# Two of DVE's three copies a tile of the transposed exponentials on ACT, and a new interleaving of the second stretch

**Trace summary.** How to read it: one execution, slowest core, us unless ns; L and a number is a source line. 1 busy time by engine, 2 the same in 40 slices (tenths; PEclk the granted TensorE clock), 3 DMA queues, 4 the chain that set the end, 5 groups by cost and what they waited for, 6 DMA issues and landing times. The chain is left out here.

```text
span 1412.0 us, 33973 instructions
## 1 busy us (share of the span) xinstructions
PE 1268.7 (90%) x11501; PEld 894.2 (63%) x11501; DVE 975.7 (69%) x2708; ACT 574.7 (41%) x1675; POOL 545.0 (39%) x721
## 2 busy tenths in 40 slices
PE   7999999999999679989998998997757999999946
PEld 4666666666666456666666666665536777777725
DVE  3766666666666446888788888877645777777737
ACT  3445444544454156656556566654200111111140
POOL 1110111011100102556555655565524777767730
PEclk9999999999999789999999999999778999999968
DMA  8532322423230000111121111111369889999758
GB/s 257 159 119 81 114 74 68 133 69 118 68 103 33 30 16 20 52 52 59 64 70 52 55 59 52 55 49 50 107 186 262 239 258 278 266 290 267 227 206 363
DMA packets 122571, 179.39 MB, mean 127 GB/s; under 512 B 23029, under 2 KB 90260, under 8 KB 120480
## 3 DMA queue, kind: packets, MB, share of 16 engines
q1 hardware_dynamic: 50992, 84.84, 19.5%
q10 hardware_dynamic: 55280, 57.73, 13.4%
q0 software_dynamic: 16128, 34.67, 7.0%
HBM read 184.59 MB, written 78.25 MB: 186 GB/s over the span
## 5 line engine op out<-in xcount | busy, mean ns | idle before, releaser
L1002 POOL DMA_INDIRECT y_d<-y,xg x208 | 205.2, 986 | 119.0 <-DVE y L998 70.6
L722 POOL DMA_INDIRECT xs_d<-xw,slot_id x128 | 133.2, 1041 | 36.8 <-issue 31.1
L971 ACT ACTIVATE ex<-bank 128x512 f32<-128x512 f32 x52 | 31.1, 598 | 280.4 <-PE bank L966 171.3
L421 ACT ACTIVATE ex<-bank,nmC 128x256 f32<-128x256 f32 x256 | 119.9, 491 | 8.7 <-DVE nmC L415 8.1
L955 DVE COPY ex<-bank 128x512 f32<-128x512 f32 x104 | 67.3, 687 | 72.8 <-PE bank L951 43.5
L434 PE MATMUL bank<-ident,ex 128*128 128x128 f32 x512 | 80.8, 282 | 27.5 <-DVE pTC L440 13.4
L434 PEld LDWEIGHTS bank<-ident,ex 128*128 128x128 f32 x512 | 57.2, 142 | 74.4 <-issue 31.0
L415 DVE TENSOR_REDUCE nmC<-bank 128x2 f32<-128x512 f32 x128 | 82.0, 684 | 7.8 <-PE bank L406 7.8
L998 DVE COPY y<-bank 128x512 f32<-128x512 f32 x104 | 71.8, 691 | 19.6 <-PE bank L992 15.6
L951 PE MATMUL bank<-ident,xg 128*128 128x128 f32 x416 | 59.2, 287 | 19.6 <-DMA xg<-xs_d 19.6
L1598 POOL COPY recxB<-recB 128x128 f32<-128x128 f32 x32 | 8.4, 292 | 177.1 <-DVE recB L1593 177.1
(11 more groups left out here) (386 smaller groups left out, 3345.7 us busy)
## 6 DMA issues: line engine op xcount, KB each, us to landing
xs_d<-zeros ACTq DMA_DIRECT2D x16, 1768.0 KB, 7.2
pTC<-in_wexp SPq DMA_DIRECT2D x104, 256.0 KB
xg<-xs_d ACTq DMA_DIRECT2D x312, 68.0 KB
cT<-in_ctx SPq DMA_DIRECT2D x32, 512.0 KB, 3.7
wh<-in_wexp SPq DMA_DIRECT2D x52, 256.0 KB
cT<-in_wexp SPq DMA_DIRECT2D x52, 256.0 KB
kTC<-in_wexp SPq DMA_DIRECT2D x52, 256.0 KB
vvC<-in_wexp SPq DMA_DIRECT2D x52, 256.0 KB
```

Source lines behind the costliest of these rows:

```text
L421: last = act.activation(ex[:, u, 256 * b:256 * b + 256], bank[hp][:, 256 * b:256 * b + 256], ACT.Exp, bias=nm[:, u, b:b + 1], accum_out=su ...
L722: pool.indirect_dma_start(out=xs_d, out_offset=bass.IndirectOffsetOnAxis(ap=slot_id[z][:, k:k + 1], axis=0), in_=xw[z][:, k, :], in_offset ...
L1002: pool.indirect_dma_start(out=y_d, out_offset=bass.IndirectOffsetOnAxis(ap=who, axis=0), in_=y[:, n, g, :], in_offset=None, bounds_check=l ...
```

**Timings so far.**

- time, median of 3 (all): 1413.94 us (1413.94, 1410.7, 1417.48)
- span of the profiled execution: 1412.0 us
- PE busy in the span: 1268.7 us, 90%
- DVE busy: 975.7 us, 69%
- ACT busy: 574.7 us, 41%
- POOL busy: 545.0 us, 39%
- PE / DVE / ACT busy in 500 to 600 us: 90.38 / 70.34 / 63.36 us
- the same in 900 to 1000 us: 83.75 / 80.38 / 50.37 us
- the same in 1000 to 1100 us: 71.33 / 51.68 / 16.31 us

**Task.**

```python
x = x + L0_xattn(layernorm(x), ctx, mask, ...)      # 8 heads of 64, 256 keys
x = x + L0_attn(layernorm(x), ...)                  # 16 heads of 16
x = x + L0_ffn(layernorm(x), ...)                   # ternary weight
x = x + L1_xattn(layernorm(x), ctx, ...)            # 16 heads of 16, 256 keys of width 192
x = x + L1_attn(layernorm(x), ...)                  # gated linear unit with relu(q k^T)^2
x = x + L1_ffn(layernorm(x), ...)                   # 160 experts, top 8, and a shared expert

# L1_xattn, the block whose copies are moved:
q = x @ Wq.T + bq;  k = context @ Wk.T + bk;  v = context @ Wv.T + bv
attn = jax.nn.softmax(jnp.einsum('bihd,bjhd->bhij', q, k) * 0.25, axis=-1)
out = jnp.einsum('bhij,bjhd->bihd', attn, v).reshape(B, NQ, 256) @ Wo.T + bo
```

**Modification.** The copy of group u from its bank to pT is on DVE for u = 6 alone; before it was on DVE for u = 2, 4 and 6. The mixing of the values waits for a count of ACT that now covers all groups but 6. The points of all stages move into two tables, one for each stretch, with the running maximum written out. ORDER1, of the first stretch, has the points of before (start plus yield). ORDER2, of the second, has new ones, for the softmax groups, the other stages, and the pieces after the last tile (order_pages and the shared expert's common_in, common_turn, common_up, common_down, common_out).

```diff
+PERIOD1, PERIOD2 = 34.25, 59.06
+ORDER2 = {
+    "keys_values": (-42.97, 143.67, 151.25, 161.85, 162.60, 166.38, 166.39, 173.20, 177.37, 180.02),
+    "stage_c": (114.52, 117.55, 127.77, 129.67, 132.32, 132.70, 137.62, 139.13, 139.89, 142.92, 147.84),
+    "scores0": (180.40,),
+    "softmax2": (181.53, 186.46, 213.71, 216.36),
+    "softmax1": (180.78, 184.94, 191.00, 197.81),
+    "softmax0": (179.26, 184.56, 204.63, 209.93),
+    "softmax3": (182.29, 193.65, 201.22, 208.41),
+    "mix": (189.48, 212.96, 220.53, 223.94, 227.72, 229.61, 231.51, 231.89, 238.70),
+    "softmax4": (196.30, 199.71, 218.26, 219.01),
+    "scores1": (192.51,),
+    "softmax5": (197.43, 205.38, 207.28, 212.20),
+    "softmax7": (200.84, 209.55, 214.85, 224.69),
+    "softmax6": (205.76, 217.12, 222.04, 228.10),
+    "stage_e": (236.81, 253.84, 259.14, 262.55, 270.12, 271.64, 274.29, 275.80, 276.56, 276.94, 278.45, 278.83, 279.21, 281.86, 282.62, 283.37, 284.13, 286.40, 287.92, 288.30, 290.19, 292.84, 293.97, 295.11, 303.44),
+    "stage_f": (300.79, 301.55, 302.30, 304.20, 305.71, 307.23, 311.01, 316.69, 320.48, 322.37, 332.59, 339.41, 343.95, 346.60, 352.28, 376.51, 377.64, 388.62, 391.27, 410.58),
+    "count_pages": (333.73,),
+    "common_in": (963.70, 1108.32, 1171.92, 1185.18, 1357.43, 1441.86, 1506.98, 1604.65),
...
+    "common_out": (1199.18, 1316.55, 1327.15, 1449.43, 1463.44, 1477.83, 1636.08, 1782.97),
+}
...
-        at = next(first[3], None)
-        if at is None:
+        if next(first[3], due) is due:
             due.remove(first)
         else:
-            first[0] = max(first[0], first[2] + at)
+            first[4] += 1
+            first[0] = max(first[0], first[2] + first[5][first[4]])
...
         def softmax(i, u):
-            yield (161.78, 161.28, 161.07, 163.97, 168.75, 169.00, 192.86, 170.02)[u]
+            yield
...
-            yield (163.54, 163.20, 162.31, 166.80, 175.29, 179.64, 199.05, 188.63)[u]
+            yield
...
-            yield (187.67, 162.00, 194.66, 169.27, 200.15, 189.54, 205.24, 196.98)[u]
+            yield
...
-            yield (196.45, 168.22, 195.16, 182.33, 203.51, 197.43, 207.47, 203.11)[u]
-            eng, en, copy = (act, "act", act.copy) if u % 2 or u == 0 else (dve, "dve", dve.tensor_copy)
+            yield
+            eng, en, copy = (dve, "dve", dve.tensor_copy) if u == 6 else (act, "act", act.copy)
...
             D.wait(pe, "pT6e", i)
-            D.wait(pe, "pT7e", i)
+            D.wait(pe, ("pT0e", "pT1e", "pT2e", "pT3e", "pT4e", "pT5e", "pT7e"), i)
...
-        parts = [(1223.50, order_pages()), (1177.75, common_in()), (1194.64, common_turn()), (1198.21, common_up()), (1203.73, common_down()), (1223.50, common_out())]
+        parts = [(0.0, p.__name__, p()) for p in (order_pages, common_in, common_turn, common_up, common_down, common_out)]
...
-            parts += [(i * period + 24.00, scores(i, m)) for m in range(2)] + [(i * period + 24.00, softmax(i, u)) for u in range(8)]
+            at = i * PERIOD2
+            parts += [(at, f"scores{m}", scores(i, m)) for m in range(2)] + [(at, f"softmax{u}", softmax(i, u)) for u in range(8)]
...
-            parts += [(i * period - 15.00, stage_c(i)), (i * period + 24.00, mix(i)), (i * period + 46.00, stage_e(i)), (i * period + 64.00, stage_f(i)), (i * period + 64.00, count_pages(i))]
-        weave(parts)
+            parts += [(at, p.__name__, p(i)) for p in (stage_c, mix, stage_e, stage_f, count_pages)]
+        weave(parts, ORDER2)
```

More of the change, by code:

```diff
@@ L41 @@
 NEG = -3.4028234663852886e38
+PERIOD1, PERIOD2 = 34.25, 59.06
+ORDER1 = {
+    "keys": (-179.44, 50.12, 57.47, 64.10, 64.10),
+    "rotate": (-134.77, 93.21, 93.21, 93.21),
+    "queries": (39.27, 39.81, 52.47, 53.15, 56.16, 62.15, 62.42, 62.85),
+    "keys_out": (63.68, 66.21, 66.21, 67.03),
+    "attend": (67.71, 68.96),
+    "unit0": (67.91, 70.37, 71.64, 75.08),
+    "unit1": (68.20, 73.86, 73.86, 77.62),
+    "unit2": (69.17, 75.16, 76.48, 84.52),
+    "unit3": (69.45, 75.48, 78.62, 81.62),
+    "values": (70.44, 74.91, 75.96, 75.96),
+    "values_out": (75.86, 80.20, 80.20, 81.25),
+    "gather": (89.20, 89.20, 90.79, 90.79, 90.79, 93.81, 93.81),
+    "latent": (96.00, 100.32, 100.39, 100.98, 102.68, 103.23, 107.16, 107.16, 108.74, 108.74, 108.74),
+    "half0": (109.23, 109.45, 112.22, 112.22, 119.22, 119.22, 121.38),
+    "clearing": (110.00, 140.00, 170.00, 200.00, 230.00, 260.00, 290.00, 320.00, 350.00, 380.00, 410.00, 440.00, 470.00, 500.00, 530.00, 560.00),
+    "half1": (110.67, 114.91, 115.23, 117.98, 120.28, 120.28, 121.59),
+    "project": (121.08, 123.71, 123.77, 124.31, 125.16, 127.87, 127.87, 127.87, 127.87, 128.77),
+    "prepare": (126.53, 128.99, 128.99, 132.93, 135.39, 135.39),
+    "keys_values": (473.87, 612.86, 625.56, 636.44, 637.80, 637.80, 641.51, 643.45, 648.65, 650.75),
+}
@@ new lines @@
+ORDER2 = {
[16 more added lines that the diff above has]
+    "common_in": (963.70, 1108.32, 1171.92, 1185.18, 1357.43, 1441.86, 1506.98, 1604.65),
+    "order_pages": (1289.67, 1305.95, 1428.23, 1450.95, 1555.44, 1588.75, 1761.77),
+    "common_turn": (1123.84, 1140.50, 1153.75, 1198.05, 1293.83, 1305.19, 1328.28, 1356.68),
+    "common_up": (1135.58, 1151.48, 1276.42, 1326.01, 1338.13, 1352.13, 1481.23, 1489.18),
+    "common_down": (1189.72, 1215.84, 1371.44, 1418.39, 1491.45, 1532.34, 1620.55, 1625.48),
+    "common_out": (1199.18, 1316.55, 1327.15, 1449.43, 1463.44, 1477.83, 1636.08, 1782.97),
+}
@@ L157, in wait, with weave @@
             eng.wait_ge(self.sem[e], i * self.per[e] + k)
-def weave(parts):
+def weave(parts, order):
     due = []
-    for start, part in parts:
-        due.append([start + next(part), len(due), start, part])
+    for start, name, part in parts:
+        next(part)
+        due.append([start + order[name][0], len(due), start, part, 0, order[name]])
     while due:
@@ L334, in stage_c @@
             z = i % 2
-            yield 131.54
+            yield
             C.wait(pe, "qx", i - 1)
@@ L349, in stage_c @@
             C.done(i, "pe", last, "yc")
-            yield 143.99
+            yield
             C.wait(dve, "yc", i)
@@ L356, in stage_c @@
             mean_var(C, i, stC, x3[:, :], "var")
-            yield 145.18
+            yield
             C.wait(pool, "var", i)
             C.done(i, "pool", power(stC), "rstd")
-            yield 146.27
+            yield
             C.wait(dve, "rstd", i)
@@ L384, in stage_c @@
             C.done(i, "pe", last, "q")
-            yield 160.29
+            yield
             C.wait(act, "q", i)
@@ L395, in scores @@
             z = i % 2
-            yield (155.05, 168.93)[m]
+            yield
             if m == 0:
@@ L476, in mix @@
             D.done(i, "pe", last, "pv")
-            yield 210.32
+            yield
             D.wait(act, "recT", i)
@@ L490, in mix @@
             D.done(i, "dve", last, "ot")
-            yield 210.82
+            yield
             D.wait(pe, "ot", i)
@@ L499, in stage_e @@
             z = j % 2
-            yield 196.97
+            yield
             D.wait(dve, "yp", j)
@@ L538, in stage_e @@
             E.done(j, "pe", last, "qk")
-            yield 233.39
+            yield
             for c in range(2):
@@ L542, in stage_e @@
             E.done(j, "pe", last, "h")
-            yield 235.02
+            yield
             E.wait(act, "qk", j)
@@ L565, in stage_e @@
             E.done(j, "pe", last, "g")
-            yield 235.46
+            yield
             E.wait(act, "u", j)
@@ L619, in stage_e @@
             mean_var(E, j, stE, X[:, j, :], "varf")
-            yield 249.89
+            yield
             E.wait(pool, "varf", j)
             E.done(j, "pool", power(stE), "rstdf")
-            yield 252.75
+            yield
             E.wait(dve, "rstdf", j)
@@ L648, in stage_f @@
             z = j % 2
-            yield 238.29
+            yield
             E.wait(pe, "xf", j)
@@ L1262, in keys @@
             z = i % 2
-            yield -179.44
+            yield
             K.wait(sp, "v3", i - 2)
@@ L1329, in queries @@
             z = i % 2
-            yield 39.27
+            yield
             if i == 0:
@@ L1340, in queries @@
             mean_var(Q, i, stA, X[:, i, :], "var")
-            yield 39.81
+            yield
             Q.wait(pool, "var", i)
             Q.done(i, "pool", power(stA), "rstd")
-            yield 52.47
+            yield
             Q.wait(dve, "rstd", i)
@@ L1374, in queries @@
             Q.done(i, "pe", last, "q")
-            yield 62.85
+            yield
             Q.wait(act, "q", i)
@@ L1434, in gather @@
             z = i % 2
-            yield 89.20
+            yield
             A.wait(dve, ("e0", "e1", "e2", "e3"), i)
             A.done(i, "dve", dve.reciprocal(rec[:, :], sums[:, :]), "rec")
-            yield 89.20
+            yield
             for j in range(2, 4):
@@ L1449, in gather @@
             A.done(i, "pe", last, "pv")
-            yield 90.79
```

(28 more changed lines are left out.)

217 lines of the change are left out of this document (108 added, 109 removed).

**Effect.** The edit saved 1.6% of the run time.

| | before | after |
|---|---|---|
| time, median of 4 | 1415.71 us | 1389.84 us |
| span of the profiled execution | 1412.0 us | 1386.6 us |
| PE busy, 600 to 900 us | 272.22 us | 287.46 us |
| first tile's norm on DVE starts (us from the start) | 521.4 | 522.3 |
| last tile's norm on DVE starts | 981.6 | 962.1 |

The ratio of the times is 0.9837, 95% interval 0.9805 to 0.987: 1.6% faster, 25.9 us between the medians, where 9 were forecast. Of the span's 25.4 us the steady second stretch gave 15 x 1.36 = 20.4, the last tile's routing 3.0, the experts 2.9; 0.9 was lost ahead of the first norm.

A forecast was written before the change was run, and what follows sets the result against it. TensorE was taken to bound the steady second stretch, so only its idle time could be won. From 1414 us, 8 came off for the moved copies and 1 for the last tile's routing: 1405 us, range 1392 to 1419.

The forecast's parts named there:

- the part of the sum that pointed there: Second stretch: moving two of three copies from DVE to ACT was to take 8 us off the time.
- the part that the forecast had put at nothing: Second stretch: the new interleaving may win or lose some of 17.5 us per 300; no gain was counted.
- TensorE as the bound: Steady second stretch: TensorE, busy 90.8 and 90.6 us of 100, sets the pace; only about 9 in 100 can be won.
- The wait for DVE's copies: Before the exponentials' transposes: 10.3 us in 300 ended with DVE's copy holding the bank; 16 us for 16 tiles, half returning.
- the ceiling of the split: Most that moving the two copies alone could win: 16 us of idle before the transposes, over 16 tiles.
- The interleaving counted as nothing: Second stretch: the new order may win or lose some of 17.5 us per 300; nothing entered the sum.
- the other 17.5 us in 300: Second stretch: TensorE's idle time outside the 10.3 us charged to DVE's copies, of 27.8 us in 300.
- DVE's load: Second stretch: DVE falls from about 84% to 80%, ACT rises from 61% to 65%; neither overtakes TensorE.
- The way to the other side: ACT's queue with seven copies delays scores and transposes 0.5 us more a tile than gained: 1422 us; slower by over 0.5%: 0.18.
- The tail: Last tile's routing: shared expert's work brought forward into idle engines, but on a serial chain; 1 us counted.

**Why the direction was right and the size wrong.**

**Main cause.** The kernel became 1.6% faster (ratio 0.9837, 1389.8 us against 1415.7; 1405 were forecast, from 1414) because the two halves of the change work only together. Moving the two copies with the old order gave 0.9967; the new order with the old copies gave 0.9993, no difference; both gave 0.9837. In 300 us of the steady second stretch TensorE stood idle for 27.8 us before, 22.8 with the split alone, 25.7 with the new order alone, and 12.5 with both, and a tile of 128 rows went from 30.68 to 30.35, 30.87 and 29.32 us. The direction came out right, but the part of the sum that pointed there gave only 0.3% by itself; that the time fell by over 0.5% is owed to the part that the forecast had put at nothing, and so to luck.

**TensorE as the bound: right.** The forecast said that only TensorE's idle time, 27.8 us in 300, could be won. Its work a tile hardly moved (272.2 us over 300/30.68 = 9.78 tiles is 27.8 us, after it 287.5 over 10.23 is 28.1), and what was won is idle time, from 2.8 to 1.2 us a tile.

**The wait for DVE's copies: found rightly, priced with the wrong rule.** The forecast took the 10.3 us in 300 that TensorE waited, ahead of transposes, for DVE's copies to free a bank, scaled it to 16 us for 16 tiles, called that the ceiling of the split and expected half, 8 us, since ACT's queue might take the rest. With the two copies moved and the old order that wait went fully, more than was expected, but only 4.7 us (1414.1 to 1409.4) came off the time. TensorE arrived earlier at the transposes of the reciprocals and waited there 5.0 us in 300 for a result of POOL that hangs on DVE, where before it had not waited. Moving those transposes later in TensorE's queue made things worse: 11.0 us in 300 at the next matmuls that wait for DVE, 1416.5 us. A wait in one row was taken as time that is free to be had; it was one of several that hide behind one another where TensorE, DVE, ACT and POOL wait for each other in turn.

**The interleaving counted as nothing: the step that failed.** The forecast said that the new order might win or lose some of the other 17.5 us in 300 and put zero for it in the second stretch. That zero is right for the order alone (1413.4 us, ratio 0.9993). It is wrong once the two copies are moved: then the new order took the kernel from 1409.4 to 1389.8 us (ratio 0.9967 to 0.9837), some 18 us, of which the profiles put about 2 behind the last tile (70.0 and 67.7 us from its norm to the first expert matmul). The order's gain was locked behind one copy, that of the third of the eight groups of exponentials in a tile (group 2): in the new order with group 2's copy left on DVE, TensorE waited 13.0 us in 300 for it, exactly as with both copies there, and the kernel took 1409.4 us; with group 4's, the other copy that was moved, on DVE in its stead it took 1398.0 us with no such wait. Group 2's copy stood behind the slot ids and page counts in DVE's queue, and group 4's transposes need its bank. With that copy still on DVE, but ahead of the ids and counts, the wait vanished and 1395.9 us were measured (ratio 0.9891). So about half of what moving this copy brings is its place in a queue: from one norm on DVE to the next in the steady part it takes 30.7 us with the copy late on DVE, 30.1 with it early there, and 29.35 with it on ACT.

**DVE's load: probably also there.** The forecast held that DVE at 84%, and 80% after the change, wouldn't matter since it doesn't overtake TensorE. It ended at 85%. With no wait for any of its copies left, one 0.69 us copy more on DVE (group 4's) still cost 0.4 us in a steady tile, and the kernel took 1398.0 us (ratio 0.988, with an interval that overlaps that of the change, 0.9837). The early copy of group 2 on DVE cost 0.75 us in a steady tile against ACT's, with 6.2 us in 300 of TensorE's waits for the next piece of DVE. So an engine at about 85% beside one at 94 or 95% was no free reserve here; whether by its load or by what each copy pushes back in its queue, no run tells. It ended there: taking the third copy off DVE as well gave 1392.5 us, nothing more.

**The way to the other side: real, but not this time.** It was that ACT's queue, with seven copies among the exponentials, would hold TensorE up, to 1422 us; the forecast gave slower by over 0.5% a chance of 0.18. In the change TensorE waits for ACT's exponentials before the transposes as little as before (3.1 and 3.0 us in 300) and for ACT's copies not at all. With ACT's queue alone in the old order, and the rest new, the same split took 1443.0 us, 2% slower than before, with 13.5 us of waits in 300 for exponentials and 9.4 for copies, and at a lower granted clock of TensorE (0.94 from 600 to 900 us). The same seven copies stood on ACT in 1409.4 and 1389.8 us too, and eight in 1392.5. So the danger was in queues that don't match, not in the number of copies.

**Which engine's order.** None by itself. With the two copies moved, the new order in TensorE's queue alone gave 1407.2 us; in all but TensorE's 1417.9; in all but DVE's and POOL's 1423.7; in all but ACT's 1443.0. Why this set of orders fits, and which wait closes first in it, no run shows.

**The tail.** The forecast counted 1 us for the shared expert's work brought into the last tile's routing. From the last norm to the first expert matmul it is 3.0 us less than before (70.7 and 67.7 us). With only the points after the last tile put back it took 72.5 us there and 1394.2 us in all, against 1389.8. The two times overlap in their intervals, and one profile each is a thin base: over all kernels this stretch took 67.9 us on average with the new points there (66.5 to 70.2) and 70.8 with the old ones (69.9 to 72.5). So some 3 us is the better estimate, where 1 was counted.

What stays open is how much of the loss with DVE's and POOL's queues old is each one's, since they were only moved together.

**What to carry to other kernels.**

When an engine at 90% waits in several places on a ring of queues, don't price a change by the one row that it removes: ask where the engine will arrive next, and which waits are now hidden behind the one that goes. A reassignment of work and a new queue order should be judged together, since either alone may show nothing; a cheap copy that holds a bank belongs where its queue can take it at once. If it can't change engines, try to move it ahead of the long arithmetic in its own queue first: here that alone took 1409 us to 1396.

**What the runs showed of the hardware.**

The same DVE instructions had different lengths in different queue orders. From 600 to 900 us the first step of the gated block's normalisation (xnE from x and lns, 128x256) took 1155 ns each before, and also with the two copies moved and the old order (the split alone), and 474 ns in the change; a step of the page arithmetic (need, 128x160) went the other way, 326 to 887 ns. The timeline of the split alone, POOL and DVE (start us, us):

```profile
719.57 0.74 POOL L367 TENSOR_TENSOR xbC<-x,bod 128x256 f32<-128x256 f32 x1
720.16 1.15 DVE L513 SCALAR_TENSOR_TENSOR xnE<-x,stE,lns 128x256 f32<-128x256 f32 x1
720.25 0.77 POOL L454 TENSOR_TENSOR recx<-recC,half 128x128 f32<-128x128 f32 x2
720.98 0.92 POOL L522 TENSOR_TENSOR xbE<-x,bout 128x256 f32<-128x256 f32 x1
```

and of the change:

```profile
709.67 0.73 POOL L416 TENSOR_TENSOR xbC<-x,bod 128x256 f32<-128x256 f32 x1
710.37 0.48 DVE L562 SCALAR_TENSOR_TENSOR xnE<-x,stE,lns 128x256 f32<-128x256 f32 x1
710.57 1.21 POOL L771 DMA_INDIRECT xs_d<-xw,slot_id  x1 [0.17 <-PE bank L483]
...
712.45 0.89 DVE L749 SCALAR_TENSOR_TENSOR need<-spot,more 128x160 f32<-128x160 f32 x1
713.07 0.85 POOL L571 TENSOR_TENSOR xbE<-x,bout 128x256 f32<-128x256 f32 x1
713.37 0.90 DVE L750 TENSOR_TENSOR_SCAN ends<-ones_e,ends,need 128x160 f32<-128x160 f32 x1
```

The long xnE has POOL's tensor instructions beside it from start to end, the short one begins as such an instruction ends and runs beside a DMA's issue. The long need overlaps POOL's tensor instruction by only 0.27 us of the 0.56 that it is longer. The Trainium skill, in "SBUF — State Buffer", section "Who interferes with whom", says that a DVE instruction with two SBUF inputs contends with a GpSimd instruction that reads SBUF. The trace agrees for xnE by these lengths, and for need only in part; no run took POOL's work away, so the cause isn't shown by itself. The new order didn't win by it: DVE's busy time a tile is 24.6 us with the split alone (242.93 over 9.88 tiles) and 25.0 us in the change (255.44 over 10.23).

Two of the mixed queue orders also ran at a lower clock. With the two copies moved and only ACT's queue in the old order PE stood idle for 32.5 us in 300, and the granted clock of that stretch was 0.94, a mixture of its two levels, against 1.00 in the change; the scores' matmuls took 466 ns in place of 409. Between the first and the last norm the same 3429 matmuls kept PE busy for 443.6 us, and in the change for 417.8: so 26 us of the 59.5 that this stretch is longer are PE's longer busy time, and not waits. The idle time alone doesn't tell when the clock falls: with only DVE's and POOL's queues old it was 21.2 us in 300 at 0.95, and in the kernel before 27.8 us at 1.00.

```profile
L630 PE MATMUL bank<-kTC,qxC 32*128 32x256 f32 x288 | 32.2, 466 | 5.5 <-ACT ex L645 5.4
```
